# Keys and values projected as [key, feature] with resident weights, and queries in a phase of their own

**Profiler page.** One profiled execution on the slowest core, in us unless ns is written; L12 is line 12 of the kernel. 1 busy time (PEld: TensorE's weight loads), 2 busy tenths in 40 slices (PEclk: granted clock), 3 DMA queues, 4 the chain that ended last, 5 costly groups with the idle time before them and its releaser, 6 DMA issues. The chain is left out here.

```text
span 3940.2 us, 56421 instructions
## 1 busy us (share of the span) xinstructions
PE 3650.6 (93%) x19670; PEld 3336.9 (85%) x19670; DVE 2249.7 (57%) x3445; ACT 1534.7 (39%) x2812; POOL 1172.5 (30%) x1220
## 2 busy tenths in 40 slices
PE   6898887899999899999999899999799999899999
PEld 6888887899999788888888688787699999878787
DVE  6777778656655477777777433432466665332422
ACT  4544444433333477777776322322311111222321
POOL 5545544234433366666666100000000000000000
PEclk8999998999999899999999999999899999999999
DMA  5454443444444333333332643643211111344543
GB/s 150 122 142 146 123 121 107 118 128 115 111 119 122 99 104 102 103 106 102 102 105 55 197 118 113 191 117 113 84 55 72 64 68 68 128 132 123 180 123 102
DMA packets 605516, 448.52 MB, mean 114 GB/s; under 512 B 191232, under 2 KB 555776, under 8 KB 605312
## 3 DMA queue, kind: packets, MB, share of 16 engines
q1 hardware_dynamic: 600944, 431.89, 38.1%
q0 software_dynamic: 4368, 14.00, 1.0%
HBM read 327.12 MB, written 118.69 MB: 113 GB/s over the span
## 5 line engine op out<-in xcount | busy, mean ns | idle before, releaser
L470 PE MATMUL pr_bank<-pr_xo,pr_wp 128*128 128x400 f32 (+1 forms) x6048 | 1127.1, 349 | 108.9 <-DVE pr_out L609 84.0
L470 PEld LDWEIGHTS pr_bank<-pr_xo,pr_wp 128*128 128x128 f32 x6048 | 1103.4, 197 | 115.7 <-issue 109.8
L1612 PE MATMUL wo_acc<-wo_w,wo_l 128*128 128x512 f32 (+1 forms) x2496 | 575.0, 392 | 23.9 <-DVE wo_l L1562 23.9
L1612 PEld LDWEIGHTS wo_acc<-wo_w,wo_l 128*128 128x128 f32 (+1 forms) x2496 | 461.1, 185 | 137.6 <-DVE wo_w L1586 23.0
L1612 PE MATMUL w_acc<-w_w,w_l 128*128 128x512 f32 (+1 forms) x2184 | 503.2, 393 | 19.8 <-DVE w_l L1562 19.8
L26 PE MATMUL hid_acc<-x1t,hid_w 128*128 128x400 f32 x2688 | 510.6, 347 | 2.0 <-DVE hid_h L1375 1.4
L1612 PEld LDWEIGHTS w_acc<-w_w,w_l 128*128 128x128 f32 (+1 forms) x2184 | 404.6, 186 | 118.3 <-DVE w_w L1586 21.7
L26 PEld LDWEIGHTS hid_acc<-x1t,hid_w 128*128 128x128 f32 x2688 | 489.1, 190 | 2.6 <-issue 1.6
L928 PE MATMUL outs<-pt,v 128*128 128x384 f32 (+3 forms) x1536 | 346.9, 347 | 40.0 <-issue 26.0
L565 DVE TENSOR_TENSOR pr_wp<-pr_wr,pr_wp 128x512 fp32r<-128x512 f32 x216 | 254.6, 1179 | 199.8 <-ACT pr_wp L488 199.5
L1030 DVE TENSOR_TENSOR pt<-turned,pt 128x512 fp32r<-128x512 f32 x384 | 263.6, 686 | 153.9 <-ACT pt L980 153.2
(11 more groups left out here) (128 smaller groups left out, 4284.9 us busy)
## 6 DMA issues: line engine op xcount, KB each, us to landing
wo_l_raw<-o_scratch SPq DMA_DIRECT2D x192, 256.0 KB, 2.8
w_l_raw<-h_scratch SPq DMA_DIRECT2D x168, 256.0 KB, 2.9
pr_wr<-in_L_xattn_Wq_dram SPq DMA_DIRECT2D x64, 512.0 KB, 6.1
q_scratch<-pr_out SPq DMA_DIRECT2D x128, 200.0 KB, 2.6
o_scratch<-o_stage SPq DMA_DIRECT2D x64, 400.0 KB, 3.7
q_raw<-q_scratch SPq DMA_DIRECT2D x64, 384.0 KB, 3.2
h_scratch<-hid_h SPq DMA_DIRECT2D x28, 800.0 KB, 3.7
pr_wr<-in_L_xattn_Wk_dram SPq DMA_DIRECT2D x40, 512.0 KB, 5.5
```

Source lines behind the costliest of these rows:

```text
L470: last = pe.matmul(bank[:, BANK[i], :n], wo[:, i, a, c, :], xo[:, i, e, c, :n], start=(not opened and c == 0 and (a, e) == PAIRS[0]), stop ...
L1612: last = pe.matmul(acc[p][:rows, :], l[j % 2][:, a, k, :rows], w[:, c, m * per + k, :], start=(m == 0 and k == 0 and (a, c) == PAIRS[0]), ...
```

**Timings so far.**

| What | before |
|---|---|
| time, median | 3948.71 us |
| the profiled execution, its own time | 3941.86 us |
| its span | 3940.2 us |
| mean granted TensorE clock (share of full speed) | 0.969 |
| busy: PE, PE weight load, DVE | 3650.6, 3336.9, 2249.7 us |
| busy: ACT, POOL | 1534.7, 1172.5 us |
| projection: first and last matmul start | 19.2 and 1321.1 us |
| stretch 0 to 40 us: PE busy | 16.27 us of 40, clock 0.79 |
| stretch 40 to 790 us: PE, DVE busy | 636.07 and 565.01 us of 750, clock 0.93 |
| stretch 790 to 1320 us: PE, DVE busy | 520.45 and 320.01 us of 530, clock 0.99 |
| stretch 1400 to 2200 us (attention): PE busy | 748.85 us of 800, clock 0.99 |

**Task.**

```python
x0 = layernorm(x)
hs = concatenate([ctx, x0], axis=1)                 # 16 x 461 x 1024
q = (x0 @ Wq).reshape(b, 100, 4, 8, 128)
k = (hs @ Wk).reshape(b, 461, 4, 128)
v = (hs @ Wv).reshape(b, 461, 4, 128)
scores = einsum('bqhgd,bkhd->bhgqk', q, k) / sqrt(128)
out = einsum('bhgqk,bkhd->bqhgd', softmax(scores), v)
x = x + out.reshape(b, 100, 4096) @ Wo
x = x + sparse_ffn(layernorm(x))                    # the rest of the kernel, not changed
```

**Change tried.** Wk and Wv are now the moving operand: the 2 x 2 blocks are halves of the hidden dimension times (Wk, Wv), with 512 columns; they are loaded once, and their seven sums are split once and stay in SBUF. The stationary operand is a pair of blocks of 128 tokens. The context and the first 64 rows of x, then the rest of x, are cut into 58 such blocks regardless of batches, so 29 groups of seven. Blocks of x are normalised on the way, and the first 800 tokens are copied into a buffer for the queries. k and v go to DRAM as [key, feature], a store for each batch that a block touches. Sums of the results are made in the output tiles themselves. The query phase that follows is the old code with 2 sets of 16 groups, the first of whose activations and first weight pair are already in SBUF. Attention reads k and v as [key, feature], splits v as it is (high part on ScalarE, rest on GpSimd) and turns k on TensorE (split from PSUM on ScalarE and VectorE).

```diff
-def project(nc, sem, x, ctx, wq, wk, wv, ident, q_dram, k_dram, v_dram, scale):
+def keyvals(nc, sem, x, ctx, wk, wv, wq, ident, xf, pair_raw, q_landed, k_dram, v_dram):
...
-    def pairs_of(s):
-        kv = [(kind, g) for kind in ("k", "v") for g in range(groups // 2)]
-        return kv if sets[s][0] == "ctx" else [("q", n) for n in range(heads // 2)] + kv
-    work = [(s, kind, n) for s in range(NS) for kind, n in pairs_of(s)]
+    width = xf.shape[3]
+    x_flat = x.rearrange("b r n -> (b r) n")
+    ctx_flat = ctx.rearrange("b k n -> (b k) n")
+    NX, NCT = batches * rows, batches * keys_ctx
+    odd = NX % P
+    full = (NCT - odd) // P
+    rest = NCT - odd - full * P
+    assert odd in (32, 64, 96) and rest and full % 2 == 0 and (NX // P) % 2 == 0
+    blocks = [[(0, "ctx", P * n, P)] for n in range(full)]
+    blocks.append([(0, "ctx", full * P + rest - P, P)])
+    blocks.append([(0, "x", 0, odd), (odd, "ctx", NCT - odd, P - odd)])
+    XB = full + 1
+    blocks += [[(0, "x", odd + P * n, P)] for n in range(NX // P)]
+    NB = len(blocks)
+    NG = NB // 2
+    RAW, TP = 2, 2
...
+    def turn_slot(t):
+        return 7 * (t // 2 - 2) + (2 if t % 2 == 0 else 4)
+    def live(t):
+        return odd if t == XB else P
+    turns = [[t for t in range(4, NB) if turn_slot(t) == p] for p in range(7 * NG)]
+    WSEQ = (0, 6, 1, 2, 3, 4, 5)
...
+        def sb(n, shape, dt=F32):
+            return mem.enter_context(nc.sbuf_tensor("kv_" + n, shape, dt))
+        raw = [sb(f"raw{i}", [P, hidden]) for i in range(RAW)]
+        sf = sb("sf", [P, 2, half, P])
+        so = sb("so", [P, 7, 2, half, P], F32R)
+        wo = sb("wo", [P, 7, 2, half, features], F32R)
+        out = sb("out", [P, 4, features])
+        s1 = sb("s1", [P, features])
+        stats = sb("stats", [P, 2, 6])
+        moments = sb("moments", [P, 2])
+        small = sb("small", [P, 7])
+        bank = mem.enter_context(nc.psum_tensor("kv_bank", [P, 4, 512], F32))
+        tp = [mem.enter_context(nc.psum_tensor(f"kv_tp{i}", [P, chunks, P], F32)) for i in range(TP)]
+        block = mem.enter_context(nc.Block())
+        spare = xf[:, :, :, :].rearrange("p c j w -> p (c j w)")
+        b11, b12, b22 = [spare[:, i * half * features:(i + 1) * half * features].rearrange("p (c n) -> p c n", c=half)
+                         for i in range(3)]
+        b21 = out[:, :, :]
+        wk_v, wv_v = wk.rearrange("(c p) n -> p c n", p=P), wv.rearrange("(c p) n -> p c n", p=P)
+        b_from = (b11, b22, b21, b12, b11, b21, b22)
+        def s_from(G, i):
+            r = pair_raw[G % 2]
+            return (r[:, 0, :half, :], sf[:, 1], r[:, 0, half:, :], sf[:, 0], r[:, 1, :half, :], r[:, 1, half:, :],
+                    sf[:, 1])[i]
...
+            def store(G, tile):
+                if tile == 0:
+                    sp.wait_ge(by_act, 2 * G + 2)
+                else:
+                    sp.wait_ge(by_dve, 5 * G + {3: 3, 2: 4, 1: 5}[tile])
+                i, j = divmod(tile, 2)
+                for p, b, key, n in rows_of(2 * G + i):
+                    sp.dma_start((k_dram if j == 0 else v_dram)[b, key:key + n, :],
+                                 out[p:p + n, tile, :]).then_inc(stored[tile], 16)
...
+        @block.gpsimd
+        def _(pool):
+            pool.memset(moments[:, :], 0.0).then_inc(cleared, 1)
+            def sums(G):
+                r = pair_raw[G % 2]
+                pool.wait_ge(filled, 2 * G + 2)
+                for t in (2 * G, 2 * G + 1):
+                    for c, j, at, n in xf_pieces(t):
+                        pool.tensor_copy(xf[:, :, j, at:at + n], r[:, t % 2, :, c:c + n]).then_inc(xf_in, 1)
+                if G:
+                    pool.wait_ge(s_low, 7 * (G - 1) + 4)
+                pool.tensor_tensor(sf[:, 0], r[:, 1, :half, :], r[:, 1, half:, :], ALU.add).then_inc(s_made, 1)
+                pool.wait_ge(s_made, 4 * G + 1)
+                if G:
+                    pool.wait_ge(s_low, 7 * G)
+                pool.tensor_tensor(sf[:, 1], sf[:, 0], r[:, 0, :half, :], ALU.subtract).then_inc(s_made, 1)
+                pool.tensor_tensor(r[:, 1, :half, :], r[:, 0, :half, :], r[:, 1, :half, :],
+                                   ALU.subtract).then_inc(s_made, 1)
+                pool.wait_ge(s_low, 7 * G + 2)
+                pool.wait_ge(s_made, 4 * G + 2)
+                pool.tensor_tensor(sf[:, 1], r[:, 0, half:, :], sf[:, 1], ALU.subtract).then_inc(s_made, 1)
+            for G in range(NG):
+                sums(G)
+                if G == 0:
+                    pool.wait_ge(t_first, 2)
+                    pool.wait_ge(b_low, 1)
+                    pool.tensor_tensor(b11, b22, b11, ALU.subtract).then_inc(t_later, 1)
+                    pool.wait_ge(b_low, 4)
+                    pool.tensor_tensor(b21, b21, b22, ALU.subtract).then_inc(t_later, 1)
...
+        @block.tensor
+        def _(pe):
+            def turn(t):
+                if t < XB:
+                    pe.wait_ge(landed[t % RAW], 16 * (t // RAW + 1))
+                else:
+                    pe.wait_ge(ready, t - XB + 1)
+                if t >= TP:
+                    pe.wait_ge(filled, t - TP + 1)
+                for c in range(chunks):
+                    last = pe.transpose(tp[t % TP][:, c, :], raw[t % RAW][:, c * P:(c + 1) * P], ident[:, :])
+                last.then_inc(turned, 1)
+            turn(0)
+            turn(1)
+            for G in range(NG):
+                for i in range(7):
+                    p = 7 * G + i
+                    pe.wait_ge(s_low, p + 1)
+                    if G == 0:
+                        pe.wait_ge(b_low, WSEQ.index(i) + 1)
+                    if i == 0 and G:
+                        pe.wait_ge(by_act, 2 * G)
+                    if i == 1 and G:
+                        pe.wait_ge(by_dve, 5 * (G - 1) + 2)
+                    if i == 2:
+                        pe.wait_ge(by_act, 2 * G + 1)
+                    if i == 3 and G:
+                        pe.wait_ge(by_dve, 5 * G)
+                    if i == 4:
+                        pe.wait_ge(by_dve, 5 * G + 1)
+                    if i == 6:
+                        pe.wait_ge(by_dve, 5 * G + 3)
+                    opened = i in (2, 4, 6)
+                    for c in range(half):
+                        for a, e in PAIRS:
+                            last = pe.matmul(bank[:, BANK[i], :], so[:, i, a, c, :], wo[:, i, e, c, :],
+                                             start=(not opened and c == 0 and (a, e) == PAIRS[0]),
+                                             stop=(c == half - 1 and (a, e) == PAIRS[-1]),
+                                             skip_group_check=opened)
+                    last.then_inc(prod, 1)
+                    if p == 0:
+                        turn(2)
+                        turn(3)
+                    for t in turns[p]:
+                        turn(t)
...
+            def high_s(G, i):
+                act.wait_ge(filled, 2 * G + 2)
+                if i in (1, 3, 4, 6):
+                    act.wait_ge(s_made, 4 * G + {1: 2, 3: 1, 4: 3, 6: 4}[i])
+                if G:
+                    act.wait_ge(prod, 7 * (G - 1) + i + 1)
+                act.activation(so[:, i, 0], s_from(G, i), ACT.Copy).then_inc(s_high, 1)
+            def high_b(i):
+                if i in (0, 6, 2):
+                    act.wait_ge(b_landed[{0: 0, 6: 3, 2: 2}[i]], 16)
+                elif i in (1, 3):
+                    act.wait_ge(t_first, {3: 1, 1: 2}[i])
+                else:
+                    act.wait_ge(t_later, {4: 1, 5: 2}[i])
+                act.activation(wo[:, i, 0], b_from[i], ACT.Copy).then_inc(b_high, 1)
+            def fill(t):
+                G = t // 2
+                act.wait_ge(turned, t + 1)
+                if G >= 2:
+                    act.wait_ge(s_low, 7 * (G - 1))
+                act.activation(pair_raw[G % 2][:, t % 2, :, :], tp[t % TP][:, :, :], ACT.Copy).then_inc(filled, 1)
...
+            def low_s(G, i):
+                dve.wait_ge(s_high, 7 * G + i + 1)
+                dve.tensor_tensor(so[:, i, 1], s_from(G, i), so[:, i, 0].bitcast(F32), ALU.subtract).then_inc(s_low, 1)
+            def low_b(k):
+                i = WSEQ[k]
+                dve.wait_ge(b_high, k + 1)
+                dve.tensor_tensor(wo[:, i, 1], b_from[i], wo[:, i, 0].bitcast(F32), ALU.subtract).then_inc(b_low, 1)
...
+            def add(to, b, part):
+                dve.tensor_tensor(to, bank[:, b, :], part, ALU.add).then_inc(by_dve, 1)
+            for k in range(7):
+                if k == 1:
+                    dve.wait_ge(b_landed[0], 16)
+                    dve.wait_ge(b_landed[1], 16)
+                    dve.tensor_tensor(b12, b12, b11, ALU.subtract).then_inc(t_first, 1)
+                if k == 2:
+                    dve.wait_ge(t_first, 1)
+                    dve.wait_ge(b_low, 2)
+                    dve.tensor_tensor(b22, b22, b12, ALU.subtract).then_inc(t_first, 1)
```

(191 more changed lines are left out.)

306 lines of the change are left out of this document (183 added, 123 removed).

**Estimate beforehand.** TensorE was taken to set the pace in the projections, with products up to 400 columns bound by stationary loads. Products 69 us plus net idle 21 us made 90 us off 3948.7: 3859 us, range 3822 to 3905.

**After the run.** Faster: a run takes 3.1% less time than it did.

| | before | after |
|---|---|---|
| time, median | 3948.71 us | 3825.93 us (3825.22 to 3826.64) |
| span of the profiled execution | 3940.2 us | 3823.5 us |
| mean granted TensorE clock | 0.969 | 0.979 |
| last matmul of the projections starts at | 1321.1 us | 1223.3 us |
| first matmul of the scores starts at | 1343.1 us | 1242.1 us |

The ratio is 0.9689 (95% interval 0.9647 to 0.9731): 122.8 us, or 3.1%, faster by the medians. Between the two profiled executions it is 116.7 us, and the start times say where: 97.8 us in the projections, 3.2 us between them and the first scores, 12.4 us in attention (836.0 to 823.6 us from the first score to the output projection), 3.3 us in everything behind, which the change leaves alone. The other 6.1 of the 122.8 us lie between executions: the profiled one of the kernel before took 3941.86 us, less than its median.

A forecast was written before the change was run, and what follows sets the result against it.

The forecast's parts named there:

- products less busy: TensorE in the projections: 924 fewer products at about equal total columns, busy 1058 us against 1127, 69 us less.
- idle time net of the new starts: TensorE idle time in the projections, savings less the costs of the new starts: 20 to 25 us less.
- up to 400 columns each product pays for its stationary load: Projections: 362- and 400-column products take 188 and 185 ns, paced by weight loads of 186 to 197 ns.
- idle time, 60 us off for eight set changes: Projections: idle before context products was 99 us, mostly behind VectorE's evacuations; eight set changes go away, 60 us off.
- The new starts: Projections: first group waiting for resident weights and splits, 15 to 20 us more; query phase's drain and splits, 20 us.
- Layer norm waits, said to shrink little: Layer norm waits, 28.7 us before the change, would shrink little.
- Attention: no change: Attention only exchanges which operand is turned, so its time was expected not to change.
- The way to be slower: Key and value groups: VectorE may wait for stores, 5 us in each of 29, 145 us, about 4004 us.

**Why the prediction was right on the whole, and where it was not.**

It said 3859 us (3822 to 3905) and faster, and the time is 3825.93 us: direction and range held, but the saving was 122.8 us and not 90, and its largest term rested on a wrong step. That the forecast came within 33 us is in part luck, as errors of opposite sign met: products less busy, 69 us expected and 40.4 measured; idle time net of the new starts, 20 to 25 expected and 57.4 measured; attention and its start, nothing expected and 15.6 us between the profiles (12.4 and 3.2).

**The main cause** of the measured gain is the set changes of the context. Before, seven times (and once more into x) TensorE waited behind VectorE, which had to split the next activations and was itself slowed by GpSimd's sums over them, and ran at 1.2 GHz for 3.4 or 6.8 us with each pause. With the sums and splits of seven context sets cut to 2 columns and every product left in place, the old kernel took 3841.57 us, 104.3 us less, and ended its projections at 1221.1 us, against 1321.1 before and 1223.3 with the whole change. The lower clock took 139.9 us of the projections before, 68.3 with the sets' work cut and 71.7 with the change. Making tokens the stationary operand removes those sets: the preparation work per group of seven stays about the same throughout the key and value phase. It also makes that work less in all: until the last projection matmul VectorE is busy 670.4 us instead of 906.8, GpSimd 384.9 instead of 582.0. No run spreads the old sums and splits evenly without making them fewer, so how much is due to the spreading alone stays open.

**Step that failed: "up to 400 columns each product pays for its stationary load", 69 us from 924 fewer products.** Products were busy only 40.4 us less, and of this the number of products is worth 16.2. The step took 188 ns for 362 columns and 185 for 400 as a floor under both. The 188 was a mean over two clocks. Taken at full clock, the median distance between starts is 166 ns for 362 columns, 183 for 400 and 227 for 512; at the lower clock it is 301, 333 and 427. Before, 306 of the distances with 362 columns are of the lower clock, 135 ns more each, which is 15 of the 22 ns between 166 and 188; the other 7 are not accounted for. At full clock throughout, before would be 2688 x 0.166 + 3360 x 0.183 = 1061.1 us, after 2436 x 0.227 + 2688 x 0.183 = 1044.9 us. The rest of the 40.4 us, 24.2, is time at the lower clock that is gone: 306 distances of 362 columns and 41 of 400 were of the lower clock before, 30 of 512 and 108 of 400 after, about 25 us less by the distances above. The new kernel with its key and value products cut from 512 to 362 columns confirmed it: 164 ns, well under the claimed floor.

**Term that was too small: idle time, 60 us off for eight set changes less 35 to 40 us for the new starts.** Net, 57.4 us came instead of 20 to 25. The 60 us themselves were near: for seven changes the old kernel without sums and splits shows 67.4 us of idle time less (99.4 to 32.0). What the prediction left out is that a pause is paid a second time, through the clock: the same run shows 32.5 us of busy time less for the very same products, as 214 fewer distances between them were of the lower clock (28.9 us). It also took too much for the new starts and nothing for the layer norm, as the next two paragraphs say. And it named only the splits as the work that delays VectorE, not GpSimd's sums beside them: with the splits cut alone 53.3 us went, with the sums alone 69.8. The mean of 2.7 us from which it priced a large split already held the collision: such a split takes 1.7 us undisturbed and 4.8 beside the fourth sum.

**The new starts** were of the right kind, but cheaper in idle time. Around the first group TensorE was idle 16.2 us for the resident splits, and at the query phase 10.5 and 6.5 us for splits plus a clock of 0.69 from 660 to 700 us, in which it was busy 15.97 of 40 us. Idle time before all products is 66.0 us with the change and 41.6 in the old kernel with the sets' work cut: 24.4 us for the new starts, where 35 to 40 were expected. The same two runs show why the whole change ends its projections 2.2 us later: these 24.4 us stand against 10.4 us of product time (1097.3 to 1086.9) and 11.9 us of layer norm waits (26.8 to 14.9) that only the change saves.

**Layer norm waits, said to shrink little:** 28.7 us before; 1.8 + 13.1 = 14.9 us after. Half of it, 13.8 us, went.

**"Attention: no change" missed 13.6 us.** With the old attention put back into the new kernel, the time was 3843.87 us, and the stretch from the first score to the output projection 834.9 instead of 823.6 us, though TensorE is busy equally long (781.0 and 780.5 us of the stretch before and after). TensorE's short pauses before output matmuls fell from 26.0 us (46 times) to 14.3 (32 times), which is nearly the whole saving of the stretch. VectorE's wait for ScalarE's copy fell with them, from 50.5 to 34.0 us; that the one causes the other is not shown.

**The way to be slower** (VectorE waits for stores in every group, 145 us) did occur, but in eight of its adds: VectorE waited 46.7 us for stores, and at most 10.0 us of it got through to TensorE.

**What to carry to other kernels.**

A mean duration over a stretch with a mixed clock hides what an operation costs: compare medians at the same granted clock before you infer a floor. Where a tuned loop has periodic extra work, such as a new operand set, look for operations of one engine that last several times their usual length beside another engine's; their cost shows up as somebody else's wait, and again as a lower clock after it. Choosing the resident operand so that no group carries the preparation of a whole set can be worth more than the products it saves: here about 100 us against 16.

**What the runs showed of the hardware that was not expected.**

VectorE's 128 x 512 split, 0.68 us by itself, took 3.37 to 3.86 us beside GpSimd sums of 3.32 to 3.73 us, both with two inputs in SBUF. VectorE's adds with one input in PSUM kept their 0.52 to 0.54 us. The Trainium skill, page "SBUF — State Buffer", section "Who interferes with whom", says that a VectorE instruction with two SBUF inputs contends with a GpSimd instruction that reads SBUF, and one with at most one SBUF input, outside the 2-port perf modes, doesn't; the trace agrees, and the runs with the sums cut show what it costs here.

A float32r matmul that has its own stationary load was started every 166, 183 and 227 ns (medians) with 362, 400 and 512 columns at 2.4 GHz: columns / 2.4 plus 15.2, 16.3 and 13.7 ns. At 1.2 GHz it was 301, 333 and 427 ns, which is columns / 1.2 with nothing added. The Trainium skill, page "TensorE: Matmul & The Clock Gate", section "Wait — 56ns, not 53.3ns?", gives for back-to-back matmuls columns / 1.2 exactly at the lower clock, with which the trace agrees, and columns / 2.4 plus about 2.5 ns at the higher one; here the measured addition is 14 to 16 ns, and the measurement decides.

The length of a pause did not settle how long the clock stayed low. In the kernel before, the pause of 4.2 us after the last product's end came with 3.4 us at the lower clock and the one of 5.4 us with 6.8 us, in each of the seven pairs (4.8 us the first time, with 3.4 us as well). With the splits of the sets cut, that first pause, still about 4.2 us (4.0 to 4.8), came with 6.8 us in six of seven sets. With GpSimd's sums cut, a pause of 2.3 us came with 3.4 us in each set, while in the new kernel pauses of 2.6 and 3.2 us left the clock at its full level. So cutting the work behind one pause can make the next one dearer, and the parts don't add up: 53.3 and 69.8 us apart, 100.0 us together.
